# Softmax attention of a fused decoder: a slot for every batch, part rows closed up to 48, fills replaced by three rows of ones

### What does this kernel compute?

```python
Q = (query @ Wq + bq).reshape(b, -1, 16, 8).transpose(0, 2, 1, 3)
K = (key @ Wk + bk).reshape(b, -1, 16, 8).transpose(0, 2, 1, 3)
V = (value @ Wv + bv).reshape(b, -1, 16, 8).transpose(0, 2, 1, 3)
scores = jnp.einsum('bhqd,bhkd->bhqk', Q, K) / sqrt(8)
attn = softmax(scores, axis=-1)
out = jnp.einsum('bhqk,bhkd->bhqd', attn, V)
return out.transpose(0, 2, 1, 3).reshape(b, -1, 128) @ Wo + bo
```

### What does the change do?

Every batch has a slot of its own. Slot 1 lies in `w1` and `w2`, the expert weights, which are idle by then; the query parts move into `w1` too. The part rows are 0 to 47, the maxima rows 48 to 50, and the matmuls read 48 and 51 rows. The fills and two memsets go; three rows of ones per batch are loaded with the keys. All gathers of the expert stage are waited for before the keys of batches 0 to 2 are loaded, and those of batch 3 are loaded after the linear attention; then all queries, then all maxima.

```diff
-        NR = 96
+        NR = 6 * AD
+        NX = NR + 3
...
-        qp_early = work[:, 2 * T:3 * T + T // 2].bitcast(BF16).rearrange("p (c t) -> p c t", c=3)
-        qp_last = arena[:, 14 * T:14 * T + 3 * S // 2].bitcast(BF16).rearrange("p (c t) -> p c t", c=3)
+        w1f = w1[:, :, :].rearrange("p e f -> p (e f)")
+        w2f = w2[:, :, :, :].rearrange("p c e d -> p (c e d)")
+        qparts = w1f[:, 2 * T:3 * T + T // 2].bitcast(BF16).rearrange("p (c t) -> p c t", c=3)
...
-        Qs_raw = [arena[:, 4 * T:6 * T], arena[:, 6 * T:8 * T], work[:, 6 * T:8 * T]]
-        Ks_raw = [arena[:, 8 * T:10 * T], work[:, 9 * T:11 * T], work[:, 4 * T:6 * T]]
-        NSLOT = 3
+        Qs_raw = [arena[:, 4 * T:6 * T], w1f[:, 0:2 * T], work[:, 6 * T:8 * T], arena[:, 8 * T:10 * T]]
+        Ks_raw = [arena[:, 6 * T:8 * T], w2f[:, 0:2 * T], work[:, 9 * T:11 * T], work[:, 4 * T:6 * T]]
...
-            e.wait_ge(kp_out, 16 * NB)
-            e.memset(Qs_raw[2], 0.0).then_inc(slot_clear, 1)
-            e.memset(Ks_raw[1], ONES).then_inc(slot_clear, 1)
...
-                    m = e.matmul(ps[:, lbank(t), f * S:(f + 1) * S], Kt[b % NSLOT][:, h, f * P:(f + 1) * P], Qt[b % NSLOT][:, h, :],
+                    m = e.matmul(ps[:, lbank(t), f * S:(f + 1) * S], Kt[b][0:NX, h, f * P:(f + 1) * P], Qt[b][0:NX, h, :],
...
-                        e.wait_ge(slot_ld[b % NSLOT], 16 * 9 * (b // NSLOT + 1))
+                        e.wait_ge(slot_ld[b], 16 * 10)
...
             def load_keys(b):
+                e.dma_start(Ks_raw[b][NR:NX, :].rearrange("p (r d) -> p r d", d=D),
+                            one_bits[0:NX - NR, :].unsqueeze(1).broadcast_to([NX - NR, 2 * T // D, D])).then_inc(slot_ld[b], 16)
...
-            e.wait_ge(slot_clear, 2)
-            load_keys(1)
-            fill(Qs_raw[0], zero)
-            fill(Qs_raw[1], zero)
-            e.wait_ge(lo_ps, NB)
-            fill(Ks_raw[0], one_bits)
-            fill(Ks_raw[2], one_bits)
-            e.wait_ge(slot_filled, 64)
-            load_keys(0)
-            load_keys(2)
-            for b in range(NSLOT):
-                load_queries(b)
...
-            load_max(0)
-            load_max(1)
-            for b in range(NSLOT, NB):
-                e.wait_ge(at_ps, AH * (b - NSLOT + 1))
-                load_keys(b)
-                load_queries(b)
-            for b in range(2, NB):
-                load_max(b)
+            for n in range(NT):
+                e.wait_ge(y_in[n], 16)
+            e.wait_ge(kp_out, 16 * NB)
+            for b in range(NB - 1):
+                load_keys(b)
+            e.wait_ge(lo_ps, NB)
+            load_keys(NB - 1)
+            for b in range(NB):
+                load_queries(b)
+            for b in range(NB):
+                load_max(b)
```

More of the change, by code:

```diff
@@ L1383, in decoder @@
         turn(3)
-        NR = 96
+        NR = 6 * AD
+        NX = NR + 3
         qf = work[:, 0:T]
         qr = work[:, T:2 * T]
-        qp_early = work[:, 2 * T:3 * T + T // 2].bitcast(BF16).rearrange("p (c t) -> p c t", c=3)
-        qp_last = arena[:, 14 * T:14 * T + 3 * S // 2].bitcast(BF16).rearrange("p (c t) -> p c t", c=3)
+        w1f = w1[:, :, :].rearrange("p e f -> p (e f)")
+        w2f = w2[:, :, :, :].rearrange("p c e d -> p (c e d)")
+        qparts = w1f[:, 2 * T:3 * T + T // 2].bitcast(BF16).rearrange("p (c t) -> p c t", c=3)
         def qp(c, b):
-            return qp_early[:, c, b * S:(b + 1) * S] if b < NSLOT else qp_last[:, c, :]
+            return qparts[:, c, b * S:(b + 1) * S]
         kf = work[:, 6 * T:7 * T]
@@ L1420, in decoder @@
         aq_sb = sem("aq_sb")
-        slot_clear = sem("slot_clear")
-        slot_filled = sem("slot_filled")
         av_sb = sem("av_sb")
@@ L1429, in decoder @@
         kstep = sem("k_split_step")
-        slot_ld = [sem(f"slot_ld{i}") for i in range(NSLOT)]
+        slot_ld = [sem(f"slot_ld{i}") for i in range(NB)]
         as_ps = sem("as_ps")
@@ L1511, in score @@
                 for h in range(2):
-                    m = e.matmul(ps[:, SBANK[s % 3], h * S:(h + 1) * S], Qt[b % NSLOT][0:NR, 2 * hp + h, f * P:(f + 1) * P],
-                                 Kt[b % NSLOT][0:NR, 2 * hp + h, :], start=True, stop=True)
+                    m = e.matmul(ps[:, SBANK[s % 3], h * S:(h + 1) * S], Qt[b][0:NR, 2 * hp + h, f * P:(f + 1) * P],
+                                 Kt[b][0:NR, 2 * hp + h, :], start=True, stop=True)
                 m.then_inc(as_ps, 1)
@@ L1605, in act_softmax @@
                 if t == 0:
-                    e.wait_ge(pq_step, 2 * (NB - 2) + 1)
-                if t == 2:
                     e.wait_ge(qp_ok[1], 3 * (NB - 1))
@@ L1705, in load_keys @@
             def load_keys(b):
+                e.dma_start(Ks_raw[b][NR:NX, :].rearrange("p (r d) -> p r d", d=D),
+                            one_bits[0:NX - NR, :].unsqueeze(1).broadcast_to([NX - NR, 2 * T // D, D])).then_inc(slot_ld[b], 16)
                 row = 0
                 for c, n in PAIRS_K:
-                    e.dma_start(Kt[b % NSLOT][row:row + n * AD, :, :].rearrange("p h t -> p (h t)"),
-                                k_scr[b, c:c + n].rearrange("c d n -> (c d) n")).then_inc(slot_ld[b % NSLOT], 16)
+                    e.dma_start(Kt[b][row:row + n * AD, :, :].rearrange("p h t -> p (h t)"),
+                                k_scr[b, c:c + n].rearrange("c d n -> (c d) n")).then_inc(slot_ld[b], 16)
                     row += n * AD
@@ L1717, in load_queries @@
                     for _ in range(n):
-                        e.dma_start(Qt[b % NSLOT][row:row + AD, :, :], qp(c, b)).then_inc(slot_ld[b % NSLOT], 16)
+                        e.dma_start(Qt[b][row:row + AD, :, :], qp(c, b)).then_inc(slot_ld[b], 16)
                         row += AD
-            def fill(slot, value):
-                e.dma_start(slot.rearrange("p (r d) -> p r d", d=D),
-                            value[:, :].unsqueeze(1).broadcast_to([P, 2 * T // D, D])).then_inc(slot_filled, 16)
-            e.wait_ge(slot_clear, 2)
-            load_keys(1)
-            fill(Qs_raw[0], zero)
-            fill(Qs_raw[1], zero)
-            e.wait_ge(lo_ps, NB)
-            fill(Ks_raw[0], one_bits)
-            fill(Ks_raw[2], one_bits)
-            e.wait_ge(slot_filled, 64)
-            load_keys(0)
-            load_keys(2)
-            for b in range(NSLOT):
-                load_queries(b)
             def load_max(b):
@@ L1740, in load_max @@
                     e.wait_ge(am_parts, 3 * b + i + 1)
-                    e.dma_start(Qt[b % NSLOT][NR + i:NR + i + 1, :, :].rearrange("o h (f t) -> o (h f) t", f=2),
+                    e.dma_start(Qt[b][NR + i:NR + i + 1, :, :].rearrange("o h (f t) -> o (h f) t", f=2),
                                 mb[:, b % 2, i, :]).then_inc(am_row[b % 2], 16)
-            load_max(0)
-            load_max(1)
-            for b in range(NSLOT, NB):
-                e.wait_ge(at_ps, AH * (b - NSLOT + 1))
+            for n in range(NT):
+                e.wait_ge(y_in[n], 16)
+            e.wait_ge(kp_out, 16 * NB)
+            for b in range(NB - 1):
                 load_keys(b)
+            e.wait_ge(lo_ps, NB)
+            load_keys(NB - 1)
+            for b in range(NB):
                 load_queries(b)
-            for b in range(2, NB):
+            for b in range(NB):
                 load_max(b)
```

### Where does the old version spend its time?

The page is one execution under the profiler, slowest core; times in us unless marked ns, Lnnn a source line. Parts: engine busy times, 40 slices in busy tenths (PEclk is TensorE's granted clock), DMA queues, the critical chain, the costliest instruction groups (busy, mean ns, idle before and its releaser), DMA issues.

```text
span 511.9 us, 8322 instructions
## 1 busy us (share of the span) xinstructions
PE 312.3 (61%) x3271; PEld 198.6 (39%) x3271; DVE 270.1 (53%) x799; ACT 145.6 (28%) x258; POOL 96.2 (19%) x121
## 2 busy tenths in 40 slices
PE   2920034570459707068706965388878949999992
PEld 1510023360348605067603654124434434444462
DVE  3599863318655895145418698488757144200005
ACT  4895000000135301123302110204537824311110
POOL 0079991002100000860060020520000000000000
PEclk9975555555559955568956995757889997999997
DMA  9993022031000020161190036250220000000001
GB/s 149 285 284 80 2 97 99 5 43 42 0 1 0 1 72 0 42 170 46 59 240 1 2 103 126 36 56 3 44 23 2 3 0 1 0 0 0 2 0 42
DMA packets 43063, 27.68 MB, mean 54 GB/s; under 512 B 5840, under 2 KB 40656, under 8 KB 42832
## 3 DMA queue, kind: packets, MB, share of 16 engines
q1 hardware_dynamic: 42512, 26.09, 21.8%
q0 software_dynamic: 512, 1.05, 0.7%
HBM read 16.16 MB, written 5.11 MB: 42 GB/s over the span
## 4 chain that ended last, share of the span: by engine, by line
PE 51%; DVE 29%; DMA 8%; issue 6%; ACT 2%; POOL 2%; SPq 1%; DVEq 0%; ACTq 0%
PE ps L1796 11%; PE ps L1512 4%; PE ps L1547 3%; DVE work L383 3%; DVE S L511 3%; PE ps L527 3%; PE ps L1016 3%; PE ps L1006 2%; PE ps L1535 2%; PE ps L352 2%; DVE ps L390 2%; PE ps L862 2%; PE ps L559 2%; PE ps L548 2%; PE ps L1786 2%
## 5 line engine op out<-in xcount | busy, mean ns | idle before, releaser
L1796 PE MATMUL ps<-work,arena 128*128 128x512 f32 x128 | 55.1, 592 | 0.0
L1609 ACT ACTIVATE work<-ps 128x512 f32<-128x512 f32 x64 | 36.3, 598 | 38.6 <-PE ps L1535 38.4
L1662 DVE TENSOR_REDUCE mS<-ps 128x2 f32<-128x512 f32 x64 | 40.3, 680 | 11.9 <-PE ps L1512 11.7
L352 PE MATMUL ps<-cst,xN 128*128 128x128 f32 x40 | 10.3, 411 | 58.5 <-DVE xN L325 58.5
L361 ACT COPY xT<-ps 128x512 f32<-128x512 f32 x10 | 5.9, 586 | 137.3 <-PE ps L352 137.3
L1796 PEld LDWEIGHTS ps<-work,arena 128*128 128x128 f32 x128 | 24.3, 190 | 30.6 <-issue 30.6
L336 DVE TENSOR_TENSOR zN<-ps,xN 128x512 f32<-128x512 f32 x4 | 2.8, 688 | 59.8 <-PE ps L1805 59.8
L352 PEld LDWEIGHTS ps<-cst,xN 128*128 128x128 f32 x40 | 6.6, 172 | 61.5 <-issue 38.8
L383 POOL TENSOR_TENSOR work<-arena,work 128x480 f32<-128x480 f32 (+14 forms) x30 | 23.2, 794 | 27.9 <-DVEq L497 27.9
L540 PE MATMUL ps<-cst,work 32*16 32x32 f32 x512 | 10.0, 230 | 29.8 <-ACT work L457 27.6
L1822 ACT ACTIVATE work<-ps,fsc 128x512 f32<-128x512 f32 x16 | 10.3, 688 | 45.9 <-PE ps L1796 45.9
(11 more groups left out here) (299 smaller groups left out, 721.9 us busy)
## 6 DMA issues: line engine op xcount, KB each, us to landing
arena<-zero SPq DMA_DIRECT2D x2, 1024.0 KB, 9.2
w<-in_w SPq DMA_DIRECT2D x1, 1792.0 KB, 12.3
w<-in_w SPq DMA_DIRECT2D x2, 896.0 KB, 9.3
xs_scr<-zero SPq DMA_DIRECT2D x1, 1344.0 KB, 6.7
arena<-xs_scr SPq DMA_DIRECT2D x3, 448.0 KB, 4.7
ys_scr<-arena SPq DMA_DIRECT2D x2, 576.0 KB, 3.4
arena<-in_h1T SPq DMA_DIRECT2D x1, 1024.0 KB, 6.8
arena<-in_h2T SPq DMA_DIRECT2D x1, 1024.0 KB, 7.9
```

What stands on the lines that cost most here:

```text
L352: nc.tensor.transpose(ps[:, banks[h], (n % 4) * P:(n % 4 + 1) * P], src[:, n, :], K("ident")).then_inc(xt_ps, 1)
L1609: e.activation(Pb[:, t % 8, :], ps[:, lbank(t), :], ACT.Exp).then_inc(ap_sb, 1)
L1662: e.tensor_reduce(mS[:, b % 2, 4 * hp + f:4 * hp + f + 3:2], ps[:, SBANK[s % 3], :].rearrange("p (h k) -> p h k", h=2), AX.X, ALU.max, neg ...
L1796: i = e.matmul(ps[:, j % 8, :], wt[:, k, m * P:(m + 1) * P], src[:, blk, k, :], start=(k == 0), stop=(k == 3))
```

### What were the times without the change?

| | |
|---|---|
| median of 3 runs | 510.53 us (507.41 to 513.48) |
| the profiled execution's own time, and its span | 513.72 us, 511.9 us |
| busy: PE, DVE, ACT, POOL | 312.3, 270.1, 145.6, 96.2 us |
| mean granted TensorE clock | 0.751 |
| zero fills of the slots, `arena<-zero` x2, 1024 KB each | issued from 256.63 us, 9.2 us to landing (median) |
| gathers `aN<-ys_scr` x8 | 5.6 us to landing (median) |
| DMA rate while the queries are loaded, 329 to 339 us | 64 GB/s, share about 0.6 |
| first scores (L1512), first logits (L1535) on the chain | 333.82 us, 349.30 us |
| 334 to 343 us, 343 to 365, 365 to 376.5: PE busy | 8.97, 18.31, 8.82 us |
| the same: granted clock | 0.50, 0.73, 0.95 |

### Faster or slower?

The edit cost 6.2% of the run time.

| | before | after |
|---|---|---|
| median | 511.31 us (507.41 to 513.48, 4 runs) | 540.57 us (540.11 to 548.14, 4 runs) |
| ratio, 95% interval | | 1.0616 [1.0502, 1.073] |
| the profiled execution's own time, and its span | 513.72, 511.9 us | 540.66, 538.8 us |
| mean granted TensorE clock | 0.751 | 0.693 |
| PE busy, DVE busy | 312.3, 270.1 us | 347.0, 270.9 us |

What follows compares the result with a forecast made beforehand. No single engine was taken to bound the kernel where the change acts; late in the expert stage a DMA, the fourth gather, does. The sum was 510.5 - 4.0 - 2.3 + 2.3 = 506.5 us, range 501.5 to 511.5.

Steps and rivals of the forecast that it cites:

- Matmuls on 48 or 51 rows stream the same columns: Attention's score and logits matmuls: fewer operand rows stream the same columns, so no gain was counted for them.
- The gathers in the expert stage: Late expert stage: without zero fills sharing the engines, a gather lands in about 2.7 us, not 6.74; 4.0 us saved.
- The last batch's slot is not reused: Attention: the last batch's slot is no longer reused, which removes PE's 2.3 us wait for it.
- The first maxima would queue behind 24 query loads: Attention, before first logits: 24 query loads instead of 18 stand ahead; maxima land near 351.5 us, new wait about 2.3 us.
- its three terms: The forecast's sum: 4.0 us off for gathers, 2.3 off for the last batch's slot, 2.3 added for the maxima.

### Why was the prediction wrong?

The prediction was 506.5 us, range 501.5 to 511.5, with 8% for slower by over 1%; it measured 540.57 us. Point by point:

- "Matmuls on 48 or 51 rows stream the same columns, so I count no gain for them." This is the step that failed. As durations at one clock it holds: at 0.50 a step of two matmuls took 0.43 us over 48 or 51 rows as over 96 or 128. But the sum had no term for the clock. With 48 rows in the scores and 51 in the logits the granted clock stayed at 0.50 from the first logits to the end of the attention (0.92 before), with PE busy 92.2 of 96.2 us, and that stretch went from 65.7 to 96.2 us. This is the main cause, and it is shown from both sides: the kernel before with these row counts alone took 542.87 us, and the changed kernel with 96 and 128 rows again took 506.52 us, with the rest of the change in it and fills of the unused rows added. Why fewer rows keep the clock down, no run shows. The Trainium skill, "TensorE: Matmul & The Clock Gate", Part 1, says that the throttled clock is the default and that activity releases it; here PE was busy for 11.5 of 11.5 us at 0.50 and the clock did not rise, so in this case a PE that is busy by the profile did not release it.
- The gathers in the expert stage would land in about 2.7 us instead of 6.74 once the zero fills are gone, for 4.0 us. The fourth landed in 2.46 us, and in the traces it is 6.7 to 6.8 us in the three kernels with the fills beside the gathers and 2.5 to 2.6 in the four without, two of which have fills behind them. (The loads of one batch's keys, which also stood ahead of the gathers, moved with the change.) The stretch from its issue to the first score became 3.6 us shorter: right, and 0.4 us short.
- The last batch's slot is not reused, which takes away a wait of 2.3 us. The wait is gone. With full rows the changed kernel's stretch from the first logits to the end of the attention was 62.2 us against 65.7 us (347.99 to 410.24, and 349.30 to 414.98), a gain of about 3.4 us, in which a slightly higher mean clock (0.95 against 0.92) has a part beside the wait.
- The first maxima would queue behind 24 query loads, land near 351.5 us and cost 2.3 us. They did queue, at 6.40 us to landing instead of 1.9, and PE waited 3.6 us. With the maxima ahead of the last queries the wait was gone, and one run took 538.21 us, 2.4 us less. The mechanism is right and its size was 1.3 us short; as the cause of the slow clock it is ruled out, since with full rows the same wait (3.7 us) left the clock at 0.95.
- A gain that was not seen: the two GpSimd memsets that the change removes (they filled a query slot with zeros and a key slot with ones). Before, they ran from 227.26 to 230.81 us, in the middle of the expert stage, and one VectorE copy that usually takes 0.30 us took 3.30 us beside them, with PE waiting 2.3 us for the next one; from 234 to 240 us the clock was then 0.80, and 1.00 in the changed kernel. From the first expert transpose (220.11 and 219.83 us) to the start of the last matmuls (253.38 and 249.19 us) it was 33.3 us before and is 29.4 us after. In the traces it is 33.0 to 33.3 us in the three kernels with the memsets, each with one copy of 3.28 to 3.35 us, and 29.3 to 29.4 us in the four without; the memsets were not removed by themselves.

The sum without the row counts, and with this gain, is 511.3 - 3.9 - 3.6 - 3.4 + 3.6 = 504.0 us, and the changed kernel with full rows took 506.52 us (502.80 to 508.90 in four runs). So the forecast of 506.5 us describes the change without its cut in rows. That the two agree to a tenth is luck: the forecast lacked the 3.9 us of the memsets, and its three terms came to a gain of 4.0 us where 3.4 were measured.

### What carries over to other kernels?

Before rows of a matmul are cut because they hold zeros, look at the granted clock of that stretch: rows that add nothing to the result may be what keeps TensorE at its upper level, and here they were worth 34 us of 540. When a stage slows down with PE busy and the matmul count unchanged, read the clock column first, and test it with the row counts alone. A small load that the next step waits for belongs ahead of bulk loads on the same queue; here it stood behind them for a wait of 3.6 us.

### What did the runs show of the hardware that was not expected?

The granted clock followed the operand rows. From the first logits to the end of the attention 48 and 51 rows (scores and logits) gave 0.50 throughout, 96 and 51 rows 0.50 throughout, 48 and 128 rows 0.50 for some 40 us and then 0.98, and 96 and 128 rows 0.92 to 0.95 on the mean. The mixing matmuls (softmax weights by values), over 128 rows into 32 columns, are the same in all of these kernels. With 96 and 128 rows the clock rose also behind an idle time of 3.7 us of PE.

Row counts also changed the pace at one clock. At 0.50 a step of two matmuls took 0.43 us in the kernels with 48 and 51 or 96 and 128 rows, and 0.54 us with 96 and 51 or 48 and 128, where TensorE's weight loads stood idle for 0.41 us between the steps. The mixed row counts, each run once, therefore do not tell how much each of the two matmuls does for the clock.

A GpSimd memset held up a VectorE copy. GpSimd of before (start us, us, instruction):

```profile
227.26 1.81 POOL L1479 MEMSET work<- 128x2048 f32 x1 [4.46 <-DMA k_scr<-work]
229.00 1.81 POOL L1480 MEMSET work<- 128x2048 f32 x1
```

VectorE of before at that time (start us, us, instruction, idle time before it):

```profile
226.64 0.30 DVE L1087 COPY arena<-w 128x258 f32 x1 [0.84 <-issue]
...
227.66 3.30 DVE L1087 COPY arena<-w 128x258 f32 x1 [0.31 <-issue]
230.88 0.27 DVE L1100 TENSOR_TENSOR arena<-ps,work 128x128 f32<-128x128 f32 x1
...
231.27 0.28 DVE L1087 COPY arena<-w 128x258 f32 x1
```

and after, without the memsets:

```profile
227.13 0.30 DVE L1087 COPY arena<-w 128x258 f32 x1 [0.24 <-issue]
...
228.44 0.30 DVE L1087 COPY arena<-w 128x258 f32 x1 [0.31 <-issue]
...
229.68 0.30 DVE L1087 COPY arena<-w 128x258 f32 x1 [0.32 <-issue]
```

The copy at 227.66 us ends at 230.96 us, 0.15 us after the second memset. The Trainium skill, "SBUF — State Buffer", section "SBUF: two separate sides", says that a pair of ports is an exclusive lock between a VectorE instruction in a 2-port mode and a GpSimd instruction, and that whichever comes second waits for the whole of the other; the trace agrees, with 3.30 us for a copy of 0.30 us that began 0.40 us after the first memset and waited out both.
